# A new interleaving of five instruction streams in a two-layer transformer kernel

**Profiler page.** One profiled execution on the slowest core, in us unless ns is written; L12 is line 12 of the kernel. 1 busy time (PEld: TensorE's weight loads), 2 busy tenths in 40 slices (PEclk: granted clock), 3 DMA queues, 4 the chain that ended last, 5 costly groups with the idle time before them and its releaser, 6 DMA issues.

```text
span 2067.4 us, 41844 instructions
## 1 busy us (share of the span) xinstructions
PE 1761.3 (85%) x16112; PEld 1340.8 (65%) x16112; DVE 1098.8 (53%) x2557; ACT 828.5 (40%) x1598; POOL 874.6 (42%) x995
## 2 busy tenths in 40 slices
PE   3657888988998888989989898998989899888888
PEld 2424676757767675766767576776757677676766
DVE  5636373655637365563736556473645547364532
ACT  2432435343353534334353433435353343534432
POOL 2313243534344353435435343534534353453445
PEclk7768999999999999999999999999999999999999
DMA  5632221313132232313123131412313141321211
GB/s 134 140 94 61 56 57 54 80 51 85 40 90 54 64 75 56 75 40 95 49 66 79 50 75 41 98 46 75 70 49 83 38 103 41 81 60 44 52 58 36
DMA packets 323318, 139.26 MB, mean 67 GB/s; under 512 B 227568, under 2 KB 308528, under 8 KB 323120
## 3 DMA queue, kind: packets, MB, share of 16 engines
q1 hardware_dynamic: 304688, 86.23, 18.2%
q0 software_dynamic: 18432, 50.36, 8.6%
HBM read 102.12 MB, written 29.88 MB: 64 GB/s over the span
## 4 chain that ended last, share of the span: by engine, by line
PE 33%; DVE 20%; POOL 13%; issue 12%; ACT 11%; SPq 7%; DMA 4%; DVEq 0%; POOLq 0%; ACTq 0%
PE s3r L1344 7%; POOL gs L712 6%; SPq L529 3%; PE s2acc L1341 3%; POOL h2l L721 3%; DVE th L1219 3%; POOL cb L691 3%; ACT p L826 3%; PE s2r L1559 2%; PE s2r L1344 2%; ACT p L886 2%; DVE mx L1052 2%; DVE m L1174 2%; DVE gs L1224 2%; PE s1a L1344 2%
## 5 line engine op out<-in xcount | busy, mean ns | idle before, releaser
L721 POOL TENSOR_TENSOR h2l<-th,h2h 128x512 f16<-128x512 f32 (+1 forms) x224 | 246.7, 1101 | 366.1 <-ACT h2h L917 365.6
L712 POOL TENSOR_TENSOR gs<-gs,cb 128x512 f32<-128x512 f32 x192 | 243.5, 1268 | 367.9 <-DVE gs L1224 365.5
L917 ACT CAST h2h<-th 128x512 f16<-128x512 f32 (+1 forms) x224 | 131.6, 588 | 469.0 <-DVE th L1219 431.2
L1344 PE MATMUL s3r<-xe,xg 128*128 128x256 f16 x2304 | 284.3, 273 | 2.6 <-DVE gs L1224 2.6
L1344 PE MATMUL s3r<-xe,xu 128*128 128x256 f16 x2304 | 283.5, 273 | 0.2 <-DVE th L1219 0.2
L1341 PE MATMUL s2acc<-xd,h2h 128*128 128x256 f16 x1536 | 263.4, 273 | 17.0 <-POOL h2l L721 16.9
L1224 DVE SCALAR_TENSOR_TENSOR gs<-th,s3r 128x512 f32<-128x512 f32 (+1 forms) x224 | 144.9, 647 | 241.5 <-ACT th L921 241.0
L1344 PEld LDWEIGHTS s3r<-xe,xg 128*128 128x128 f16 x2304 | 224.8, 98 | 32.7 <-DVE gs L1224 6.2
L1344 PEld LDWEIGHTS s3r<-xe,xu 128*128 128x128 f16 x2304 | 223.9, 98 | 32.0 <-issue 5.7
L691 POOL DMA_DIRECT2D cb<-comb_d x384 | 227.4, 599 | 20.7 <-issue 11.0
L1219 DVE TENSOR_TENSOR th<-s3r,gs 128x512 f32<-128x512 f32 x192 | 132.5, 690 | 184.6 <-POOL gs L712 160.5
(11 more groups left out here) (280 smaller groups left out, 3212.4 us busy)
## 6 DMA issues: line engine op xcount, KB each, us to landing
cb<-comb_d POOLq DMA_DIRECT2D x128, 192.0 KB, 3.4
part_d<-part SPq DMA_DIRECT2D x32, 512.0 KB, 3.2
cb<-comb_d POOLq DMA_DIRECT2D x128, 128.0 KB, 3.0
stacks<-part_d SPq DMA_DIRECT2D x192, 64.0 KB, 2.4
va<-v_d SPq DMA_DIRECT2D x512, 8.0 KB
cb<-comb_d POOLq DMA_DIRECT2D x128, 64.0 KB, 3.0
land<-part_d SPq DMA_DIRECT2D x96, 64.0 KB, 2.7
part<-part_d SPq DMA_DIRECT2D x96, 64.0 KB, 3.4
```

The source lines that it names most:

```text
L712: g.tensor_tensor(gc2[:, p % 2, :], gs2[:, p % 2, :], cb2[:, 2 * (p % 6):2 * (p % 6) + 2, :].rearrange("p a s -> p (a s)"), ALU.mult).then ...
L721: g.tensor_tensor(h2l[0:m, n % 2, 0:w], th2[0:m, n % 2, 0:w], h2h[0:m, n % 2, 0:w], ALU.subtract).then_inc(sem("h2l_made"), 1)
L917: s.copy(h2h[0:m, n % 2, 0:w], th2[0:m, n % 2, 0:w]).then_inc(sem("h2h_made"), 1)
L1344: ins = nc.tensor.matmul(bk, lhs[i][k], rhs[j][k], start=first, stop=last)
```

**Timings so far.**

- median of 3 runs: 2069.18 us (2060.97 to 2069.64)
- profiled execution, its own time: 2069.18 us, span 2067.4 us
- PE busy: 1761.3 us (85%)
- DVE, ACT, POOL busy: 1098.8, 828.5, 874.6 us
- mean granted TensorE clock: 0.969

**Reference program.**

```python
xn = _layernorm(x, axis=-1)
x = x + L0_attn(xn) + L0_ffn(xn)      # 16 heads of 16, causal; silu(gate)*up, hidden 704, int weights with scales
xn = _layernorm(x, axis=-1)
x = x + L1_attn(xn) + L1_ffn(xn)      # latent attention, 16 heads, L = 64, causal
# L1_ffn: 32 experts of 96 hidden units, weights of the 6 best by a sigmoid router, and a shared part of 192
act = silu(einsum('td,edf->tef', x, wg)) * einsum('td,edf->tef', x, wu)
routed = einsum('tef,efd,te->td', act, wd, combine)
```

**Change tried.** The five strings are replaced by others of the same length, with the same count of each digit. No instruction is added or removed; the steps of the five streams are merged in another order. In "body", the steps of stream "1" that hold the transposes of the attention output, its product, the transposes of the norm and the Gram product move from places 6, 8, 14 and 16 to 6, 9, 14 and 17 (counted from 0), and the eight steps of its first score pass from 41, 42, 45, 47, 50, 52, 53, 54 to 41, 44, 47, 49, 50, 51, 52, 53. "start", "first", "late" and "end" change more.

```diff
 ORDERS = {
-    "body": ("022020121120201010010212212022120222012021100121021211131300201023100101011011310300034003"
-             "41000040303043003403303033133343103"),
-    "start": ("021020022010020120031000010110111010020202210002300011303010041331112312410131002333141020"
-             "32310040303022123430322021233431110"),
-    "first": ("001001210202121010033111201232000220001310213111000130102102210213211011113013043001323003"
-             "24201002040104000043220423023330333"),
-    "late": ("022002120142210241021002100121222102221222101211111003102130044312024130010001303113113100"
-             "03003400100000303003001003333331033"),
-    "end": ("212000011220121022104212212020421221220200211100212110001131022304031131304314003100433000"
-             "00001300100001330130313030131033303"),
+    "body": ("022022100112201001002102212122210122022201021021211111031030201023100101011011301000043303"
+             "41000040303043003433043310303331033"),
+    "start": ("202021002020010013011200020010000020122110001302003330310110014122403301020123243321233111"
+             "00413013103132204412213010313230110"),
+    "first": ("001001210022121001310311210200003200131101012010310221013031012311321013114201302300100401"
+             "20300400224122000324203204303330332"),
+    "late": ("042220120012120421011220121220021224202201111114210212131020301020131330013014310011010300"
+             "03300303000003034000001000333133331"),
+    "end": ("200001021210212120122441220400012200212221040022020110001110002001021131423031021330101304"
+             "11300101310331333133031003000330303"),
 }
```

**Outcome.** Slower: a run takes 0.88% more time than it did.

The change makes the kernel slower: 2083.80 us against 2066.34 us (medians of 6 runs each), a ratio of 1.0088 with a 95% interval of 1.0063 to 1.0113. The forecast was 2054 us.

What follows compares the result with a forecast made beforehand. The prediction took TensorE to bound the kernel, so only idle time could move: 2069 us, less 12 us over 13 body turns and 3 us at the start, gave 2054 us, with a range of 2026 to 2080 us.

Steps and rivals of the forecast that it cites:

- Only idle time can move, and TensorE bounds the turn: Whole kernel: instructions stay the same, so only TensorE's idle time can change, about 13 us of a 119.0 us body turn.
- Net -0.9 us of idle time a turn: Body turns: closed waits less new score-step waits give -0.9 us a turn, about -12 us over 13 turns.
- The waits of the output product and the Gram product close, 1.7 us a turn: Layer 1, body: one more step of other work ahead of each mostly closes both waits, 0.75 + 0.93 us a turn.
- Back-to-back score steps cost 0.8 us a turn: First score pass, body: five adjacent steps instead of three add up to four bank waits, about 0.8 us a turn.
- The start gives 3 us: Start of the kernel: weight conversion moves earlier, an estimated -3 us net of the norm and score steps it delays.
- The way to the other side: Body: score steps and expert steps against GpSimd open about 2 us a turn, giving 2083 us; slower by over 0.5%: 0.21.

**Why the prediction was wrong.**

The main cause of the 17.5 us is that the new body string leaves TensorE too little work over a serial chain. A turn is one pass of the kernel's main loop, 13 in all. From the step that ends in layer 1's v product to layer 1's first scores (the stretch below) the chain runs over the router on VectorE, the transposes of the combine weights, ScalarE's copy, the save and the twelve stack loads on SyncE. The step with the v product moved three places later (22 to 25) and the first scores kept their place (41). That took 20.09 - 16.70 = 3.4 us of TensorE's work out of the stretch and put 102.29 - 98.95 = 3.3 us into the rest of the turn, but the stretch shrank by only 20.84 - 19.29 = 1.55 us, since the chain takes that long. TensorE waited for the last link, the loads, before (0.53 us a turn) and after (0.81 us), so the chain set the length of the stretch in both; even the 1.55 us came from the chain, as ScalarE's copy started 1.59 us and no longer 3.24 us behind the transposes, and the other links kept their length within 0.15 us. The difference is the 1.79 us that each turn grew, 21.4 us over the twelve turns measured in the traces. Most of it shows as one line, 1.78 us a turn of the transposes waiting for the router.

What shows it: with the new body string alone the kernel took 2088.6 us. With 14 of its 125 places put back, those around the v product, it took 2071.5 us, which is 12.3 of the 17.5 us, and the work over the stretch was 20.26 us again. TensorE's work in a whole turn is 107.04 us before and 107.03 us after, so the 1.79 us are idle time. With the stack loads issued ahead of the save, which cuts the router out of the way to the scores, the changed kernel took 2075.5 us and the stretch 18.33 us; that takes the last links off but leaves the router wait at 1.78 us, and the same exchange took more off the original kernel (2051.0 us), so it doesn't undo the loss. About 5 us are not pinned to single steps; in the run with 14 places back the rest of the turn is 0.86 us longer than in the original.

Point by point:

- **Only idle time can move, and TensorE bounds the turn.** This held: its busy time is 1758.0 us after and 1761.3 before.
- **Net -0.9 us of idle time a turn.** This failed: it came out as +1.79 us. Idle time inside the stretch grew by 1.84 us, which the sum had no term for, and outside it the total stayed (12.01 and 11.96 us).
- **The waits of the output product and the Gram product close, 1.7 us a turn.** This failed. The forecast counted steps put in between, not microseconds. Ahead of the output product one expert step gave way to two score steps: TensorE's work from the transposes to the product fell from 1.93 to 1.28 us a turn, and the wait grew from 0.84 to 1.10 us. Ahead of the Gram product one score step was added. That wait kept its length (0.83 and 0.84 us), since the product starts 2.54 us after its transposes in both; the gain of 0.54 us came in another line, as the score step had itself waited that long for VectorE's maxima and no longer does. Other waits took it back, such as that of the second score pass for its loads (3.6 to 9.4 us in all).
- **Back-to-back score steps cost 0.8 us a turn.** This failed: more waits (62 against 51) with the same total, 13.5 against 13.8 us. Four more waits of the 0.27 us that the forecast took for one would also be 1.1 us, not 0.8.
- **The start gives 3 us.** Not shown. The first transposes of the combine weights come at 166.65 us after and 168.38 us before, but over all traces they come at 165.6 to 168.4 us with the old start string and at 165.1 to 168.1 us with the new one, and the kernel with the new body alone (2088.6 us) can't be told from the one with all five strings new (2083.8 us), as their intervals overlap.
- **The step that was missed.** The forecast looked at waits that were there and never asked which step had none because it just made it. Before, the router ended at 1007.19 us and its transposes started at 1007.24 us, so a step with 0.05 us to spare stood in the list of waits with 8.5 us in all, 6.0 of them in the first turn. The change took 1.8 us of TensorE's work from between the v product and these transposes (8.60 to 6.81 us a turn), and the wait of 1.78 us is what was left.
- **The way to the other side, 2083 us by new waits of about 2 us a turn.** The number was near 2083.8, but partly by luck: its place was wrong, as it named GpSimd and the score steps, and 2 us in each of 13 turns on top of 2069 us would be 2095 us. The wait of the expert down products for GpSimd fell, from 16.9 to 13.5 us.

A first explanation after the result, that this one wait was the price, fell as well. A wait of this kind put into the original kernel, by moving the transposes one place earlier (1.24 us a turn), cost 2.7 us, not 16; two places earlier (2.55 us a turn) it cost 35 us, of which about a third was work that took longer, with 16 rather than 5 periods at the lower clock. Taken out of the changed kernel by moving the step on all engines it cost 48 us more: ScalarE's copy, and with it the loads behind the save, came 2.1 us later still, and work took 1.8 us a turn longer, with 12 periods at the lower clock against 1. With the loads ahead of the save the same move cost nothing (2072.6 against 2075.5 us). Moved on TensorE alone, the router wait fell by 1.35 us a turn, yet the stretch stayed at 19.27 us and the time rose to 2092.4 us, more than the chain accounts for. The Trainium skill says in "PSUM — Partial Sum Buffer", section "Engine vs sequencer instructions", that the queues of ScalarE, VectorE and GpSimd are strict first in, first out; the trace agrees, as the copy stood 3.68 us behind its transposes for two operations of layer 0 that were listed ahead of it. SyncE's queue did the same with the twelve loads behind one save, as these runs show.

**What to carry to other kernels.**

When steps are merged in another order, sum TensorE's microseconds between the start of each dependency chain and the step that ends it, over all engines that the chain passes, and compare with the chain's own length; counting steps in between misleads, and steps that wait for nothing today may have no time to spare. A wait in the list is where TensorE met the chain, not what the chain costs: in these kernels, when the step moved, much of the wait turned up at a later one. Look in every issuing queue for transfers that stand behind a wait they don't need; exchanging two such blocks in this kernel's original form gave 0.74%, in the changed one 0.4%.

**What the runs showed of the hardware.**

TensorE's granted clock fell at places with waits close together, and this made small changes of order cost more or less than their idle time. In five of the twelve turns of the original kernel a part around the Gram product ran at the lower of the two levels (1.2 GHz). There TensorE waits 0.20, 0.54 and 0.84 us within 4 us (in the turn shown here 0.65, 0.54 and 0.84 us). The same waits stand in the seven turns that kept the full clock, so they don't tell by themselves when the clock falls. The windows of 7 us, before and after (window, length, busy time of PE, PEld, DVE, ACT and POOL, then PEclk, DMA share and GB/s):

```profile
990.00:997.00 7.00, 4.98 (x44) 3.77 (x44) 5.95 (x12) 1.75 (x4) 1.15 (x1) 0.76 0.01 2
```

```profile
999.00:1006.00 7.00, 5.42 (x62) 4.27 (x60) 6.13 (x13) 1.82 (x5) 1.15 (x1) 1.00 0.01 2
```

The changed kernel had one such turn of twelve. From the Gram product to the step with the v product the original kernel took 4.81 us at the full clock and 5.45 us in the five turns that had such a period, although a wait of 0.70 us for VectorE, a few us behind the Gram product, was gone in them. The changed one took 7.36 us, and 8.61 us in its one such turn. So the new order gave back some 2 us over the twelve turns (five times 0.64 us less one time 1.25 us). Two kernels with longer waits had more periods at the lower clock: 16 in twelve turns with the transposes two places earlier (a wait of 2.55 us), and 12, most of them just behind the wait, where the first scores waited 3.38 us. The twelve matmuls of the gate product behind one such wait took 2.70 us, against 1.47 us for the same group elsewhere.
